# A graph layer on one core: fewer slots and held blocks, a fifth hi buffer, wider part sums, split halves chosen by estimated clocks, and row 15's scale inside the last step

**Trace summary.** How to read it: one execution, slowest core, us unless ns; L and a number is a source line. 1 busy time by engine, 2 the same in 40 slices (tenths; PEclk the granted TensorE clock), 3 DMA queues, 4 the chain that set the end, 5 groups by cost and what they waited for, 6 DMA issues and landing times.

```text
span 962.0 us, 8786 instructions
## 1 busy us (share of the span) xinstructions
PE 827.1 (86%) x2760; PEld 512.7 (53%) x2760; DVE 662.8 (69%) x1021; ACT 499.7 (52%) x602; POOL 101.4 (11%) x119
## 2 busy tenths in 40 slices
PE   0087797798898998899899999899989998999996
PEld 0032342343343464556565666567767766777774
DVE  0521521613514477798989898978898988889996
ACT  6343043042040553848373636368796754679782
POOL 2000000000000000000000100000011100424532
PEclk9999999999999999999999999999999999999999
DMA  8999999999999999999999999899999999798790
GB/s 361 420 420 420 420 419 420 421 419 420 418 417 421 418 419 417 421 419 418 420 384 409 371 401 369 348 344 422 419 417 405 399 410 387 284 399 344 283 346 33
DMA packets 56492, 372.82 MB, mean 388 GB/s; under 512 B 6400, under 2 KB 6400, under 8 KB 12544
## 3 DMA queue, kind: packets, MB, share of 16 engines
q1 hardware_dynamic: 56448, 372.27, 95.1%
HBM read 368.05 MB, written 4.19 MB: 387 GB/s over the span
## 4 chain that ended last, share of the span: by engine, by line
PE 45%; DMA 27%; DVE 16%; issue 5%; ACT 5%; SPq 1%; POOL 0%; POOLq 0%; DVEq 0%; ACTq 0%
DMA slot<-adj_dram 15%; DMA slot<-flat_dram 12%; PE prod L537 11%; PE prod L550 7%; PE prod L552 6%; PE prod L554 6%; PE resident L537 6%; DVE slot_r L640 6%; PE resident L550 3%; ACT slot L849 2%; PE resident L554 2%; PE resident L552 2%; DVE part L632 2%; ACT hi L842 2%; DVE acc L648 2%
## 5 line engine op out<-in xcount | busy, mean ns | idle before, releaser
L842 ACT ACTIVATE hi<-slot 128x1024 fp32r<-128x1024 f32 x224 | 230.5, 1053 | 164.3 <-PE prod L554 63.1
L640 DVE TENSOR_TENSOR slot_r<-slot,hi 128x1024 fp32r<-128x1024 f32 x224 | 270.6, 1238 | 48.9 <-ACT hi L842 48.5
L537 PE MATMUL prod<-slot,y 128*128 128x512 f32 x592 | 271.6, 600 | 26.0 <-DMA slot<-adj_dram 22.5
L849 ACT ACTIVATE slot<-slot 128x2048 f32<-128x2048 f32 (+3 forms) x122 | 172.3, 1413 | 231.0 <-DMA slot<-flat_dram 230.8
L537 PEld LDWEIGHTS prod<-slot,y 128*128 128x128 f32 x592 | 111.5, 192 | 152.5 <-issue 144.2
L648 DVE TENSOR_TENSOR acc<-acc,prod 128x512 f32<-128x512 f32 x151 | 101.7, 680 | 115.3 <-PE prod L537 103.2
L537 PE MATMUL resident<-slot,y 128*128 128x512 f32 x288 | 132.6, 597 | 18.3 <-DMA slot<-adj_dram 18.3
L550 PE MATMUL prod<-hi,y_hi 128*128 128x512 f32 x274 | 127.9, 467 | 8.7 <-DVE slot_r L640 8.6
L552 PE MATMUL prod<-slot_r,y_hi 128*128 128x512 f32 x330 | 130.4, 395 | 0.0
L554 PE MATMUL prod<-hi,y_lo 128*128 128x512 f32 x274 | 107.6, 393 | 0.0
L537 PEld LDWEIGHTS resident<-slot,y 128*128 128x128 f32 x288 | 53.2, 191 | 77.5 <-issue 75.3
(11 more groups left out here) (93 smaller groups left out, 713.2 us busy)
## 6 DMA issues: line engine op xcount, KB each, us to landing
slot<-adj_dram SPq DMA_DIRECT2D x256, 1024.0 KB, 12.3
slot<-flat_dram SPq DMA_DIRECT2D x87, 1024.0 KB, 13.4
y<-x_dram SPq DMA_DIRECT2D x16, 256.0 KB, 6.6
slot<-x_dram SPq DMA_DIRECT2D x16, 256.0 KB, 9.8
out_dram<-slot SPq DMA_DIRECT2D x16, 256.0 KB, 9.0
lam_sb<-lam_dram SPq DMA_DIRECT2D x1, 0.5 KB, 2.9
```

The source lines that it names most:

```text
L537: mm = pe.matmul(bank(x), y[:, p, k * D:(k + 1) * D], slots[b.slot][:, k * W:(k + 1) * W], start=(begins and done == 1), stop=(last and do ...
L640: nc.vector.tensor_tensor(slots_r[b.slot][:, cols], slots[b.slot][:, cols], hi_part(n, F32), ALU.subtract).then_inc(lo_ready, 1)
L842: nc.scalar.activation(hi_part(n), slots[b.slot][:, h * HALF:(h + 1) * HALF], ACT.Copy).then_inc(hi_ready, 1)
L849: ins = nc.scalar.activation(part_of, part_of, ACT.Copy, accum_out=flat_sum[:, b.r, k, j:j + 1])
```

**Old kernel.**

| | before |
|---|---|
| median of 3 runs | 962.88 us |
| profiled execution: its own time, its span | 963.83 us, 962.0 us |
| mean granted TensorE clock | 0.989 |
| TensorE busy | 827.1 us (86%) |
| VectorE busy | 662.8 us (69%) |
| ScalarE busy | 499.7 us (52%) |
| DMA moved | 372.82 MB, mean 388 GB/s |
| queue 1, share of 16 engines | 95.1% |
| block loads | 256 for products or held, 87 flat |

**Task.**

```python
# N = 8192, D = 128; adj is a dense float32 array of 8192 x 8192
lambda_max = 1.0 + relu(lambda_)
alpha = (2.0 * lambda_max - 2.0) / lambda_max
beta = 2.0 / lambda_max
Ak = alpha * I + beta * adj
row_sum = Ak.sum(axis=1)
d = power(row_sum, -0.5)            # inf becomes 0
A = d[:, None] * Ak * d[None, :]
return layernorm(x + A @ x)         # over the 128 columns, eps 1e-5
```

**Change tried.** The slots go from 19 to 18, the hi buffers from 4 to 5. At most 12 blocks are held in the steps up to 6 and 10 later, where it was 14 and 11. `part` is 1024 wide: a block's sum is two additions of 1024 columns instead of four of 512, with one fold of the two halves for each row. `split_quota`, a number of split halves for each step from a formula, goes; `split` walks the program with estimated clocks of DMA, ScalarE, VectorE and TensorE and gives each product 0, 1 or 2 split halves, the number with which its estimated end is earliest. The scale of row 15 leaves the step before the last; its three pieces stand behind the first three blocks of the last step, whose items begin with rows 5 and 6. The banks of the last step rotate from where they stand, and the row scales of the output are formed behind block 4.

```diff
-SLOTS = 19
+SLOTS = 18
-HELD_MAX = 11
-HELD_EARLY = 14
+HELD_MAX = 10
+HELD_EARLY = 12
-HI_BUFS = 4
+HI_BUFS = 5
+PLAIN_US = 1.73
+SPLIT_US = 1.41
+HI_US = 1.06
+LO_US = 1.2
+GATHER_US = 0.65
+MARGIN_US = 0.3
+FIRST_FINAL = (5, 6)
+DEFERRED = ("scale", "ready", "parts")
+FINAL_CHAIN = {0: "scale", 1: "ready", 2: "parts"}
+SCALES_AT = 4
...
-            again.sort(key=lambda x: (x.r < np_ - RESIDENT - 2, x.r))
+            again.sort(key=lambda x: (x.r not in FIRST_FINAL, x.r < np_ - RESIDENT, x.r))
...
-    def split_quota(self, st):
-        if st.t < SPLIT_FROM:
-            return 0
-        gathers = sum(x.r < self.np_ - RESIDENT for x in st.items)
-        products = sum(len(x.blocks) for x in st.items)
-        loads = len(st.ups) + sum(b.sum_no is None for x in st.items for b in x.blocks)
-        vector = 0.6 * gathers + 2.6 * len(st.sums) + (4.0 if st.ups else 2.25 * self.np_)
-        tensor = 3.41 * products + (1 if st.ups else 0.45 * self.np_)
-        even = int((0.97 * tensor - vector) / 1.45)
-        if st.t < self.np_ // 2:
-            even = min(even, int((tensor - LOAD_US * loads + 4) / 0.31))
-        return max(0, min(2 * products, even))
...
+    def split(self):
...
+        def choose(b, st, first):
+            nonlocal act, dve, pe
+            oldest = st.t if st.ups else st.t - 1
+            begin = max(pe, landed[b])
+            if first and first.g is not None and self.bank_free(first) > 0:
+                begin = max(begin, taken[self.bank_free(first) - 1])
+            best = None
+            for n in ((2,) if b.c < oldest else (0, 1, 2) if b.c >= SPLIT_FROM else (0,)):
+                a, v, p = act, dve, begin if n == 2 else max(begin, y_at[b.c])
+                p += PLAIN_US * (2 - n)
+                ends = []
+                for i in range(n):
+                    m = len(half_end) + i
+                    bufs = HI_BUFS + (2 * WIDE_SLOTS if st.t >= WIDE_FROM else 0)
+                    old = (half_end + ends)[m - bufs] if m >= bufs else 0.0
+                    a = max(a, landed[b], old) + HI_US
+                    v = max(v, a + 0.1) + LO_US
+                    p = max(p, v + MARGIN_US, parts_at[b.c]) + SPLIT_US
+                    ends.append(p)
+                if best is None or p < best[0]:
+                    best = p, a, v, n, ends
+            pe, act, dve, n, ends = best
...
-        part = sb("part", [P, W])
+        part = sb("part", [P, HALF])
...
-                    link(nc.vector.tensor_tensor(part[:, :], src[:, :W], src[:, W:2 * W], ALU.add))
+                    nc.vector.tensor_tensor(part[:, :], src[:, :HALF], src[:, HALF:], ALU.add).then_inc(summed, 1)
                 else:
                     dve.wait_ge(summed, b.sum_no)
-                    for k in range(2):
-                        link(nc.vector.tensor_tensor(part[:, :], part[:, :], src[:, k * W:(k + 1) * W], ALU.add))
-                link(nc.vector.tensor_tensor(part[:, :], part[:, :], src[:, 2 * W:3 * W], ALU.add))
-                nc.vector.tensor_tensor(part[:, :], part[:, :], src[:, 3 * W:], ALU.add).then_inc(summed, 1)
+                    link(nc.vector.tensor_tensor(part[:, :], part[:, :], src[:, :HALF], ALU.add))
+                    nc.vector.tensor_tensor(part[:, :], part[:, :], src[:, HALF:], ALU.add).then_inc(summed, 1)
...
-                if r >= 1:
-                    low_row(r).then_inc(folded, 1)
+                if held_sums[r]:
+                    dve.wait_ge(summed, sums_to[r])
+                    ins = nc.vector.tensor_tensor(part[:, :W], part[:, :W], part[:, W:], ALU.add)
+                    if r >= 1:
+                        link(ins)
+                        ins = low_row(r)
+                else:
+                    ins = low_row(r)
+                ins.then_inc(folded, 1)
...
+                    elif st.t == LAST - 1 and kind in DEFERRED:
+                        continue
...
-            gather_to(plan.first_final)
             for q, (e, b) in enumerate(final_blocks):
                 split_lo(b)
+                if FINAL_CHAIN.get(q) == "scale":
+                    scale(LAST)
+                elif FINAL_CHAIN.get(q) == "ready":
+                    ready(LAST)
+                elif FINAL_CHAIN.get(q) == "parts":
+                    parts(LAST)
+                if q == SCALES_AT:
+                    gather_to(plan.first_final)
+                    row_scales()
```

More of the change, by code:

```diff
@@ L34 @@
 LOAD_US = 2.49
+PLAIN_US = 1.73
[3 more added lines that the diff above has]
+GATHER_US = 0.65
+FLAT_US = 2.1
+SUM_US = 2.4
+MARGIN_US = 0.3
[3 more added lines that the diff above has]
+SCALES_AT = 4
 FLAT_FROM = 11
@@ L139, in arrange @@
             at = max(at, 4)
-        out, todo = order[:at] + [("fold", row)], ["rows", "scale", "ready"]
+        out, todo = order[:at] + [("fold", row)], ["rows", "scale", "ready", "parts"]
         for e in order[at:]:
@@ L160, in __init__ @@
         self.place()
+        self.split()
     def choose(self, np_):
@@ L173, in choose @@
         return held
-    def split_quota(self, st):
-        if st.t < SPLIT_FROM:
-            return 0
-        gathers = sum(x.r < self.np_ - RESIDENT for x in st.items)
-        products = sum(len(x.blocks) for x in st.items)
-        loads = len(st.ups) + sum(b.sum_no is None for x in st.items for b in x.blocks)
-        vector = 0.6 * gathers + 2.6 * len(st.sums) + (4.0 if st.ups else 2.25 * self.np_)
-        tensor = 3.41 * products + (1 if st.ups else 0.45 * self.np_)
-        even = int((0.97 * tensor - vector) / 1.45)
-        if st.t < self.np_ // 2:
-            even = min(even, int((tensor - LOAD_US * loads + 4) / 0.31))
-        return max(0, min(2 * products, even))
     def number(self):
-        self.products, self.sums, self.flats, self.halves, self.loads = [], [], [], [], []
-        self.split_end, self.plain_end = {}, {}
+        self.products, self.sums, self.flats, self.loads = [], [], [], []
         self.at, self.release = {}, {}
         self.last_lower, self.row_user = {}, {}
-        self.gathers, self.half_step = [], []
+        self.gathers = []
         pos = 0
         for st in self.steps:
[L197 to L201, removed]
             for kind, e in st.order:
@@ L229, in number @@
                         self.products.append(b)
[L230 to L242, removed]
                         if b not in self.at:
@@ L248, in number, with land, gather_to, chain @@
                             self.last_lower[b.r] = e
-        self.wide_half = next(n for n, v in enumerate(self.half_step) if v >= WIDE_FROM)
+        final = self.steps[-1]
+        rotating = [x for x in final.items if x.g is not None]
+        self.first_final = rotating[0].g
+        self.turn_bank = (self.first_final + 2) % BANKS
+        for i, x in enumerate(rotating):
+            x.bank = (self.first_final + i % 2) % BANKS
+    def split(self):
+        self.halves, self.split_end, self.plain_end = [], {}, {}
+        self.wide_half = None
+        last_t = self.steps[-1].t
+        dma, act, dve, pe = 5.0, 0.0, 0.0, 0.0
+        ended, finished, landed, y_at, parts_at, scaled_at = {}, {}, {}, {}, {}, {}
+        half_end, taken = [], [0.0] * len(self.gathers)
+        seen = [0]
+        self.estimate = {}
+        def land(b):
+            nonlocal dma
+            dma = max(dma, ended.get(b.prev, 0.0) + 0.3) + LOAD_US
+            landed[b] = dma + 1.0
+        def gather_to(count):
+            nonlocal dve
+            while seen[0] < count:
+                x = self.gathers[seen[0]]
+                dve = max(dve, finished[x]) + GATHER_US
+                taken[seen[0]] = dve
+                seen[0] += 1
+        def chain(kind, r):
+            nonlocal dve, pe
+            if kind == "fold":
+                dve = max(dve, flat_end) + 1.2
+                if r >= 1:
+                    x = self.last_lower[r]
+                    if x.g is not None:
+                        gather_to(x.g + 1)
+                    dve = max(dve, finished[x]) + 0.65
+                scaled_at[r] = dve
+            elif kind == "rows":
+                pe = max(pe, scaled_at[r] + 0.1) + 0.5
+                finished[self.row_user[r]] = pe + 0.2
+            elif kind == "scale":
+                gather_to(self.row_user[r].g + 1)
+                dve += 0.7
+                self.estimate[r] = dve
+                scaled_at[r] = dve + 1.3
+            elif kind == "ready":
+                dve = max(dve, scaled_at[r]) + 0.8
+                y_at[r] = dve
+            elif kind == "parts":
+                dve += 1.0
+                parts_at[r] = dve
+        def choose(b, st, first):
[20 more added lines that the diff above has]
+            pe, act, dve, n, ends = best
+            half_end.extend(ends)
+            ended[b] = pe
+            if n and self.wide_half is None and st.t >= WIDE_FROM:
+                self.wide_half = len(self.halves)
+            for h in range(2 - n, 2):
```

(86 more changed lines are left out.)

**Predicted.** The prediction took the DMA queue as the limit to about 480 us, then TensorE, then a stop in the last step. Terms: +5 - 2 - 6 - 5 = -8 us, giving 955 us, range 945 to 966.

**Outcome.** Run time went down by 1.7%.

The changed kernel takes 947.08 us (median of 4 runs, 946.94 to 947.51) where the kernel before takes 963.67 us in the same comparison (4 runs): the ratio is 0.983, with a 95% interval of 0.9812 to 0.9847. That is 16.6 us faster. The profiled execution took 947.15 us, with a span of 945.4 us, against 962.0 us before.

The account below looks back on a forecast made before the run.

Parts of the forecast that it names:

- TensorE's order of limits: DMA up to 480 us, TensorE later, a stop at row 15's scale: Whole kernel before: DMA queue limits to about 480 us, then TensorE; last step adds a 5.1 us wait for a split.
- Three more loads add about 5 us: Three held blocks dropped, so loaded again: two loads where DMA is full, one later; about 5 us added, perhaps 7.5.
- VectorE's 22 us less buys six more split halves, 2 us: Row sums shrink by 22 us; a third spent in late steps buys six split halves at 0.32 us of TensorE each.
- The choice and the fifth buffer take back half of 13 us of stops, 6 us: Between 480 and 760 us: about half of TensorE's 13 us of waits for splits and issue recovered, 6 us.
- The 5.1 us stop at row 15's scale goes: Last step: preparing it ahead of the scale removes TensorE's 5.1 us wait for a split; 5 us in the sum.
- The rival: the three loads cost 7.5 us and the choice recovers nothing, 965 us: DMA queue also full at 760 to 800 us; only the 5 us stop is gained; no separate chance given.

**Why the prediction had the direction and half of the size.**

The forecast was 955 us, in a range of 945 to 966, for a gain of 8 us; measured was 947.1 us, 16.6 us faster. That lies inside the range, 2 us from its lower end.

The main cause of the gain is that TensorE stops less for split halves that are not ready. In the trace, these stops fall from 33.1 to 9.5 us; 9.8 us more waiting for DMA and 3.1 us more for `acc` take some of it back. Of the 16.6 us by which the span is shorter, 10.6 us are less idle time and 6.0 us less busy time of TensorE, with the same matmuls. Five stretches of some 3.4 us at half clock are gone, which fits the lower busy time (five times 1.6 us is an estimated 8). How much of the gain hangs on the clock is not shown: with the old order of the last step put back alone, the changed kernel had a stretch of 6.8 us at half clock again, but its TensorE was busy only 0.5 us longer, and the changed kernel's own runs took the same time within 0.6 us at mean clocks of 0.993 to 0.997.

One change is enough for most of it: where the split halves stand. The number is 292 in both kernels. The old formula spread them evenly over a step, also to products at which VectorE was adding up blocks or ScalarE was at flat sums; the new choice gives most of those none or one and others two. For the 16 products of step 6, in program order:

```
before 1121121211211212
after  1011122100011122
```

The choice also moves halves between steps: step 3 has 12 where it had none, steps 5 to 8 have 68 for 86, and the last step has 97 for 89. No run separates the place within a step from the number in it.

With these choices alone put in the kernel before, it took 950.8 us beside 963.1, 12.3 us less, and the stops for splits fell from 33.1 to 18.2 us. With the old order of the last step put back alone, the changed kernel took 3.5 us more.

But the parts stand in for one another. Without the new choice and with all else, the kernel took 950.9 us, also 12.2 us less than before. Without the fifth buffer alone it took 950.6 us. With the old numbers and no fifth buffer it took 953.8 us, and with the old numbers and the old narrow sums 954.0 us, both still 10 us less than the kernel before. So the choice is not needed for those 10 us, and of the buffer and the wide sums one was missing each time. What both kernels had besides is the new last step, at which the stop of 5.1 us was, and the fewer held blocks and slots; what these give with the old numbers was not run. A late split has several cures (a block split elsewhere, a buffer more, VectorE free sooner). The choice was worth 12.3 us where the others were absent and 3.8 us where they were present; the others were not run alone. A stop that is cured turns in part into a wait for DMA: with the old numbers TensorE stopped 13 us more for splits than in the changed kernel and waited 7.5 us less for DMA.

Step by step:

- *TensorE's order of limits: DMA up to 480 us, TensorE later, a stop at row 15's scale.* The last two were right. For the first, the share of DMA was at full between 240 and 480 us, yet TensorE stopped 11.0 us there for splits and 10.3 us for blocks. A full queue did not mean that the engine behind it kept pace. After the change it stopped 1.4 us for splits and 18.5 us for blocks there.
- *Three more loads add about 5 us.* The three loads came (346 for 343), the 5 us cannot be seen: row 8's scale, with both early second loads ahead of it, came 4.1 us earlier than before. It looks as if in the kernel before part of the queue's full share brought blocks for which TensorE was not yet ready. What the held blocks alone cost was not run.
- *VectorE's 22 us less buys six more split halves, 2 us.* This failed in part. VectorE was busy 27.8 us less, 20.6 us of it in the row sums (22 were reckoned, with four additions and two for every block; a row's first block takes one fewer, and each row now has a fold), and the wide addition took 1.22 us as reckoned. There were no more split halves in all. Steps 10 to 15 did have six more (175 for 169), but they were moved there from earlier steps. The lighter load seems to have worked by having splits ready sooner: with the old numbers of halves, narrow sums cost 2 to 3 us and the stops for splits rose from 22.5 to 26.2 us.
- *The choice and the fifth buffer take back half of 13 us of stops, 6 us.* The mechanism was right and the size was not: between 480 and 760 us the stops went from 12.8 to 1.7 us, and those between 240 and 480 us, which the sum left out, from 11.0 to 1.4. This is the term that was sized at half: between the scales of rows 7 and 13 the changed kernel gained 12.0 us (3.6 to 15.6).
- *The 5.1 us stop at row 15's scale goes.* It shrank to 1.8 us. Ahead of what is left, ScalarE waited 11.9 us for a block that landed at 773.0 us, so the rest of the stop is a wait for DMA. With the old order alone put back, the stop was 5.3 us and the end came 3.5 us later.
- *The rival: the three loads cost 7.5 us and the choice recovers nothing, 965 us.* This did not happen. DMA's share is indeed full from 760 to 840 us, and the lead over the kernel before shrinks from 18.8 us at row 14's scale to 16.6 us at the end. But the loads were made up for by a queue that lost less of its share ahead of that (0.99 to 1.01 from 480 to 720 us, for 0.94 to 1.01).
- *Left out: the clock.* In the kernel before, the stretch of 760 to 800 us and others had a mean clock of 0.97. That was five stretches at half clock. The 6.0 us of TensorE's busy time that are gone fit them; their share of the gain is not shown.

**What to carry to other kernels.**

Where a fast path needs another engine's preparation, place it by when that engine is free and not evenly; the same number of fast pieces, placed otherwise within and between the steps, gave 12.3 us here. Look for short stops of the matmul engine also in stretches where DMA's share is full, and read the granted clock in stretches of a few microseconds: the 0.97 in a mean of 40 us was 3.4 us at half clock behind one stop here. Do not add up what several cures of one wait bring alone; run the kernel with one left out as well as with one alone.

**What the runs showed of the hardware.**

In the kernel before, the granted clock fell to half for some 3.4 us behind single stops of TensorE of 1.79, 2.08, 2.18, 2.81 and 5.08 us. Whether it falls does not hang on the stop's length alone. With the old even numbers of split halves and all else new, stops of 1.80, 1.77 and 1.95 us (at 389, 443 and 616 us) had no such stretch behind them. With four buffers besides, one of 1.81 us at 389 us had such a stretch and one of 2.65 us (at 617 us) had none, and with five buffers and narrow sums one of 3.28 us (at 471 us) had none. With four buffers and the new choice, a wait of 2.00 us for a block at 142 us had one, where waits of 1.43 to 1.97 us at the same place in the other kernels had none.

How long the clock stays low does not follow from the stop either. The same stop of 3.88 us at 471 us had 6.8 us at half clock in one kernel (470.0 to 476.8 us, so from inside the stop) and some 3.4 us in another. Two stops of 5.3 us at row 15's scale had 6.8 us each, again from inside the stop, and the one of 5.08 us in the kernel before had 3.4 us.

The Trainium skill, "TensorE: Matmul & The Clock Gate", section "What's actually happening", says of the gate that its timing is free-running and not tied to the kernel's start. By that rule equal stops may or may not bring a fall; the stops above, with and without one, agree.

At half clock the 512-column matmuls of the split halves started 0.427 us apart, at full clock 0.232 us. The same page of the Trainium skill, section "Wait — 56ns, not 53.3ns?", states 426.7 and 215.7 ns for that width: the trace agrees at half clock and is 16 ns slower at full clock in these passes.
